# First group's weights split ahead, unit 0's rope in three pieces, later turns in units 4 and 6, and last values and routing in another order

**Profiler page.** How to read it: one execution, slowest core, us unless ns; L and a number is a source line. 1 busy time by engine, 2 the same in 40 slices (tenths; PEclk the granted TensorE clock), 3 DMA queues, 4 the chain that set the end, 5 groups by cost and what they waited for, 6 DMA issues and landing times.

```text
span 295.0 us, 6320 instructions
## 1 busy us (share of the span) xinstructions
PE 277.4 (94%) x2522; PEld 213.3 (72%) x2522; DVE 206.6 (70%) x357; ACT 163.8 (56%) x243; POOL 193.4 (66%) x149
## 2 busy tenths in 40 slices
PE   7698999949999999999999999999899999979995
PEld 7586777737777788777768777777677688758883
DVE  5899774495377968468796946699769395874543
ACT  2647976354755453455654344546534663658872
POOL 2325969938576849499395949528683865769882
PEclk9999999968999999999999999999999999999999
DMA  6980000000000000032000000000000000000101
GB/s 215 350 255 0 2 2 1 2 0 2 0 2 1 2 2 0 12 134 72 3 0 2 2 0 2 2 0 2 0 3 0 2 1 2 1 0 0 39 0 36
DMA packets 7613, 8.52 MB, mean 29 GB/s; under 512 B 912, under 2 KB 6432, under 8 KB 7328
## 3 DMA queue, kind: packets, MB, share of 16 engines
q1 hardware_dynamic: 7584, 8.12, 8.8%
HBM read 7.59 MB, written 0.52 MB: 28 GB/s over the span
## 4 chain that ended last, share of the span: by engine, by line
PE 64%; DVE 13%; POOL 12%; issue 6%; ACT 3%; DMA 1%; POOLq 1%; DVEq 0%; ACTq 0%
PE ps L448 17%; PE ps L467 17%; POOL w_split L1304 10%; PE ps L390 7%; PE ps L392 6%; PE ps L391 6%; PE ps L502 4%; PE ps L481 2%; PE ps L396 2%; DVE cT_all L918 2%; POOL rstd L1226 1%; PE ps L495 1%; DVE rope_s L945 1%; DVE ps L969 1%; DVE ps L950 1%
## 5 line engine op out<-in xcount | busy, mean ns | idle before, releaser
L1236 POOL TENSOR_TENSOR half_sum<-e_buf 128x512 f32<-128x512 f32 x64 | 88.0, 1396 | 64.9 <-DVE e_buf L964 64.9
L747 ACT ACTIVATE e_buf<-ps 128x1024 f32<-128x1024 f32 x64 | 64.0, 1027 | 67.3 <-PE ps L448 67.3
L964 DVE TENSOR_SCALAR e_buf<-e_buf 128x1024 f32<-128x1024 f32 x64 | 59.3, 951 | 33.5 <-ACT e_buf L747 33.5
L448 PE MATMUL ps<-q_sb,k_rot 32*128 32x256 f32 x1024 | 64.3, 387 | 3.0 <-DVE k_rot L1159 1.5
L448 PEld LDWEIGHTS ps<-q_sb,k_rot 32*128 32x128 f32 x1024 | 49.4, 184 | 14.5 <-issue 9.6
L467 PE MATMUL ps<-e_buf,v_sb 128*64 128x256 f32 x512 | 58.8, 382 | 0.0
L467 PEld LDWEIGHTS ps<-e_buf,v_sb 128*64 128x64 f32 x512 | 35.3, 137 | 21.5 <-issue 5.3
L1304 POOL TENSOR_TENSOR w_split<-e_buf,w_split 128x512 fp32r<-128x512 f32 x31 | 40.0, 1303 | 11.7 <-ACT w_split L869 8.4
L1244 POOL TENSOR_TENSOR key_sum<-half_sum 128x512 f32<-128x512 f32 x32 | 44.0, 1395 | 1.3
L1173 DVE TENSOR_TENSOR e_buf<-e_buf,ps 128x512 f32<-128x512 f32 x32 | 21.4, 685 | 18.5 <-ACT e_buf L863 12.4
L863 ACT ACTIVATE e_buf<-ps,b_sb 128x512 f32<-128x512 f32 x32 | 21.9, 688 | 7.7 <-PE ps L392 7.6
(11 more groups left out here) (128 smaller groups left out, 482.6 us busy)
## 6 DMA issues: line engine op xcount, KB each, us to landing
w_ffn_raw<-w_t SPq DMA_DIRECT2D x2, 1024.0 KB, 5.8
cT_all<-ctx_in SPq DMA_DIRECT2D x1, 768.0 KB, 8.1
e_buf<-wk SPq DMA_DIRECT2D x1, 512.0 KB, 3.9
e_buf<-wq SPq DMA_DIRECT2D x1, 512.0 KB, 4.6
e_buf<-wv SPq DMA_DIRECT2D x1, 512.0 KB, 5.9
o_sb<-consts SPq DMA_DIRECT2D x1, 512.0 KB
wo_sb<-wo SPq DMA_DIRECT2D x1, 512.0 KB
cT_all<-consts SPq DMA_DIRECT2D x1, 512.0 KB, 3.5
```

The costliest lines, as they stand in the source:

```text
L448: ins = mm(bank(h)[:, (kt % 2) * NQ:(kt % 2 + 1) * NQ], k_rot[rows, n % 2, half, kt * P:(kt + 1) * P], q_sb[rows, n % 2, half, :], start=( ...
L747: nc.scalar.activation(e_at(n, r)[:, 2 * i:2 * i + 2, :, :].rearrange("p h k q -> p (h k q)"), flat(ps[i][:, :, :]), ACT.Exp, scale=SCALE) ...
L964: v.tensor_scalar(e, e, E_MIN, E_MAX, ALU.max, ALU.min).then_inc(clip_done, 1)
L1236: ins = nc.gpsimd.tensor_tensor(half_sum[:, r, heads, :], e[:, heads, 0, :], e[:, heads, 1, :], ALU.add)
```

**Old kernel.**

| | before |
|---|---|
| median of 3 runs (lowest to highest) | 297.32 us (297.16 to 297.39) |
| profiled execution: its own time | 296.8 us |
| its span | 295.0 us |
| busy: PE / DVE / ACT / POOL | 277.4 / 206.6 / 163.8 / 193.4 us |
| chain that ended last | PE 64%, DVE 13%, POOL 12%, issue 6% |
| longest PE idle put down to one wait | 3.86 us, at 63.20 us |
| granted TensorE clock, slices 9 and 10 of 40 (59.0 to 73.8 us) | 0.6 and 0.8; 0.9 or more in all others |

**Reference program.**

```python
x = x + cross_attention(_layernorm(x), ctx)       # x (4, 256, 128), ctx (4, 512, 128)
x = x + moe_ffn(_layernorm(x))                    # 8 experts, two per token

# cross_attention: 16 heads of 64, fp32
q = layer_norm(latents) @ Wq
k, v = split(layer_norm(context) @ Wkv)
k = apply_rope(k, cos, sin)                       # keys only
attn = softmax(clip(q @ k^T * scale, -11, 11))
out = (attn @ v) @ Wo + bo

# moe_ffn
logits = x @ router_w^T;  top two, softmax of the two -> combine (T, 8)
hmid = gelu(x @ w1[e]^T + b1[e]);  y = hmid @ w2[e]^T + b2[e]
out = sum over e of combine[:, e] * y
```

**Patch.** In the fill only the columns of the first head group (256 of 1024) of the three weights are split ahead; the rest is split later, its low parts all on GpSimd. The first keys are computed in an order that takes the context's low part last, with five fewer warming matmuls ahead. The latents' high part moves from ScalarE to VectorE. Unit 0's rope goes in pieces of 128, 128 and 256 columns instead of two of 256, and its scores wait for one piece at a time. The statistics of batch 1's context go behind unit 1's rope, and the queries of unit 2 ahead of the values of unit 1. The turns of units 3 and 4 go to units 4 and 6, the shifts behind two clips, and the output bias to unit 4. In unit 14 the last exponentials go ahead of the value copies. In the expert stage the second routing is spread over three chunks, and its logits get a bank of their own.

```diff
-WARM = (24, 14)
+WARM = (24, 9)
+FIRST = GH * DH
+ROPE0 = ((0, P), (P, 2 * P), (2 * P, NK))
-TURN_UNIT = (1, 1, 2, 3, 4)
+TURN_UNIT = (1, 1, 2, 4, 6)
-BIAS_UNIT = 3
+BIAS_UNIT = 4
+        LOGITS_B = (4, 2)
...
             def keys(n):
                 b, g = divmod(n, G)
-                if g == 0:
+                if g == 0 and b:
                     pe.wait_ge(split_done, 2 * b + 2)
+                if n == 1:
+                    pe.wait_ge(rest_lo_done, 3)
...
+            def first_keys():
+                pe.wait_ge(w_lo_done, 2)
+                pe.wait_ge(c_hi_done, 1)
+                for half in range(2):
...
+                    mm(... w_split[WK_HI] ..., c_parts[:, 0, 0, :], start=True, stop=False)
+                    mm(... w_split[WK_LO] ..., c_parts[:, 0, 0, :], start=False, stop=False)
+                pe.wait_ge(split_done, 2)
+                for half in range(2):
...
+                    ins = mm(... w_split[WK_HI] ..., c_parts[:, 0, 1, :], start=False, stop=True)
+                ins.then_inc(k_filled, 1)
...
             def scores(n, r):
                 if r == 0:
-                    if n == 0:
-                        pe.wait_ge(rope0_half, 1)
-                    else:
+                    if n:
                         pe.wait_ge(rope_done, n + 1)
...
                 for kt in range(2 * r, 2 * r + 2):
+                    if n == 0 and r == 0:
+                        pe.wait_ge(rope0_part, kt + 1)
...
             def slot(n):                                  # TensorE
+                if n == 0:
+                    pe.wait_ge(q_done, 2)
+                    queries(2)
                 if n + 1 < UNITS:
                     values(n + 1, 0)
                     values(n + 1, 1)
...
-                    queries(n + 2)
+                    if n:
+                        queries(n + 2)
                     keys(n + 2)
...
             def slot(n):                                  # ScalarE
-                if n in (3, 4):
+                if n in TURN_UNIT[3:]:
+                    i = TURN_UNIT.index(n)
                     act.wait_ge(shift_done, 2)
...
+                if n == UNITS - 2:
+                    exps(n, 1, 1)
                 if n + 1 < UNITS:
                     values_out(n + 1, 0)
                     values_out(n + 1, 1)
-                exps(n, 1, 1)
+                if n != UNITS - 2:
+                    exps(n, 1, 1)
...
-            weight_hi(0)
+            weight_hi(0, 0, FIRST)
...
             context_hi(0)
-            act.wait_ge(affine0x, 1)
-            latents_hi(0)
-            weight_hi(1)
-            weight_hi(2)
+            weight_hi(1, 0, FIRST)
+            weight_hi(0, FIRST, INNER)
+            weight_hi(2, 0, FIRST)
             queries_out(0, FIRST_QUERY_B[0])
+            weight_hi(2, FIRST, INNER)
+            weight_hi(1, FIRST, INNER)
...
             def slot(n):                                  # VectorE
-                if n == 3:
-                    shifts(4, c_slot(2 * KT), 2 * KT)
                 if more:
                     rotate_sin(n + 1)
                     rotate_cos(n + 1)
...
                     rotate_sum(n + 1)
+                if n == 0:
+                    norm_stats([c_rows[:, t, :] for t in range(KT, 2 * KT)], c_slot(KT)).then_inc(var_done, 1)
                 clip(n, 0, 0)
                 clip(n, 0, 1)
+                if n == 3:
+                    shifts(4, c_slot(2 * KT), 2 * KT)
...
-            weight_lo(0)
+            first_weight_lo(0)
...
+            first_latents()
             dve.wait_ge(affine0, 1)
-            dve.wait_ge(affine0x, 1)
-            split_first()
-            weight_lo(1)
+            first_context_lo()
+            first_weight_lo(1)
             dve.wait_ge(in_rope, 32)
-            for r in range(2):
+            for i, (c0, c1) in enumerate(ROPE0):
...
             norm_stats([x_all[:, t, :] for t in range(QT, TT)], x_slot(QT), twice=True).then_inc(var_done, 1)
-            norm_stats([c_rows[:, t, :] for t in range(KT, 2 * KT)], c_slot(KT)).then_inc(var_done, 1)
...
                 if n == ROUTE_AT[1] + 1:                  # expert stage
                     route(1, "split")
+                if n == ROUTE_AT[1] + 2:
                     route(1, "weigh")
+                if n == ROUTE_AT[1] + 3:
+                    route(1, "spread")
...
-            pool.wait_ge(w_hi_done, 4)                    # GpSimd
-            nc.gpsimd.tensor_tensor(w_split[:, WV_LO:WV_LO + INNER], ...).then_inc(wv_lo_done, 1)
+            rest_lo(6, WV_HI, WV_LO, 2, 0, FIRST)
+            for odd in range(2):
+                rest_lo(5, WK_HI, WK_LO, 0, FIRST, INNER, ...)
+            rest_lo(8, WQ_HI, WQ_LO, 1, FIRST, INNER, ...)
+            rest_lo(8, WV_HI, WV_LO, 2, FIRST, INNER)
```

More of the change, by code:

```diff
@@ L218, in query_order @@
         def query_order(w):
-            return w.rearrange("p (g a i) -> p g a i", g=G, a=2)
+            return w.rearrange("p (g a i) -> p g a i", a=2, i=P)
         def query_order_raw(w):
-            return w.rearrange("p (g i a) -> p g a i", g=G, a=2)
+            return w.rearrange("p (g i a) -> p g a i", a=2, i=P)
         exp_raw = flat(cT_all[:, 0:2, :])
@@ L266, in build @@
         w_lo_done = sem("w_lo_done")
-        wv_lo_done = sem("wv_lo_done")
+        rest_lo_done = sem("rest_lo_done")
         sel_done = sem("sel_done")
@@ L290, in build @@
         rope_done = sem("rope_done")
-        rope0_half = sem("rope0_half")
+        rope0_part = sem("rope0_part")
         q_filled = sem("q_filled")
@@ L409, in keys @@
                 ins.then_inc(k_filled, 1)
+            def first_keys():
+                pe.wait_ge(w_lo_done, 2)
+                pe.wait_ge(c_hi_done, 1)
+                for half in range(2):
+                    at = half * P
+                    mm(ps[KEY_P][:, half, :], w_split[:, WK_HI + at:WK_HI + at + P], c_parts[:, 0, 0, :],
+                       start=True, stop=False)
+                    mm(ps[KEY_P][:, half, :], w_split[:, WK_LO + at:WK_LO + at + P], c_parts[:, 0, 0, :],
+                       start=False, stop=False)
+                pe.wait_ge(split_done, 2)
+                for half in range(2):
+                    at = half * P
+                    ins = mm(ps[KEY_P][:, half, :], w_split[:, WK_HI + at:WK_HI + at + P], c_parts[:, 0, 1, :],
+                             start=False, stop=True)
+                ins.then_inc(k_filled, 1)
             def queries(n, to=QUERY_B):
                 b, g = divmod(n, G)
+                if n == 1:
+                    pe.wait_ge(rest_lo_done, 4)
                 if g == 0:
@@ L424, in values @@
                 w = GH * DH
+                if n == 1:
+                    pe.wait_ge(rest_lo_done, 5)
                 if n:
@@ L530, in route @@
                     for i, t in enumerate(tiles):
-                        ins = mm(to[:, i * E:(i + 1) * E], hT[:, t * P:(t + 1) * P], router_sb[:],
+                        ins = mm(bank(LOGITS_B[r])[:, i * E:(i + 1) * E], hT[:, t * P:(t + 1) * P], router_sb[:],
                                  start=True, stop=True)
@@ L535, in route @@
                     pe.wait_ge(comb_done, r + 1)
+                    if r:
+                        pe.wait_ge(hT_lo_done, r + 1)
                     for i, t in enumerate(tiles):
@@ L543, in slot @@
                 if n == 0:
-                    pe.wait_ge(wv_lo_done, 1)
+                    pe.wait_ge(rest_lo_done, 1)
                     values(0, 0, FIRST_VALUE_B)
@@ L575, in slot @@
                 if n + 2 < UNITS:
-                    if n == 0:
-                        pe.wait_ge(q_done, 2)
                     for i in range(len(MORE)):
@@ L603, in _ @@
             keep_warm(WARM[1], 7)
-            pe.wait_ge(w_lo_done, 2)
-            keys(0)
+            first_keys()
             pe.wait_ge(w_lo_done, 3)
@@ L745, in exps @@
                     act.wait_ge(w_lo_done, 3)
-                    act.wait_ge(wv_lo_done, 1)
+                    act.wait_ge(rest_lo_done, 5)
                 nc.scalar.activation(e_at(n, r)[:, 2 * i:2 * i + 2, :, :].rearrange("p h k q -> p (h k q)"),
@@ L791, in slot @@
                     normalise_all([(x_rows[:, t, :], x_all[:, t, :], x_slot(t)) for t in range(2 * QT, TT)], norm_more[2])
-                if n in (3, 4):
+                if n in TURN_UNIT[3:]:
+                    i = TURN_UNIT.index(n)
                     act.wait_ge(shift_done, 2)
-                    normalise_all([(c_rows[:, t, :], c_rows[:, t, :], c_slot(t))
-                                   for t in range((n - 1) * KT, n * KT)], norm_more[n])
+                    normalise_all([(c_rows[:, t, :], c_rows[:, t, :], c_slot(t)) for t in range(*MORE[i][1:])], norm_more[i])
                 if n == 0:
@@ L828, in slot, with weight_hi @@
                     route(0, 2)
-            def weight_hi(i):
+            def weight_hi(i, c0, c1):
                 act.wait_ge(in_qkv[i], 16)
```

(63 more changed lines are left out.)

**Estimate beforehand.** TensorE was taken to hold most of the chain of waits. Gains of 1.9 (fill), 6.1 (unit 3), 1.3 (unit 14) and 0.7 us (experts) sum to 10.0, taking 297.3 to 287.3 us, range 285.3 to 290.3.

**Outcome.** Faster: a run takes 2.7% less time than it did.

| | before | after |
|---|---|---|
| median (lowest to highest) | 297.36 us (297.16 to 299.18) | 290.09 us (288.38 to 290.20) |
| ratio of the times, 95% interval | | 0.9731 (0.9686 to 0.9776) |
| profiled execution: time, span | 296.8, 295.0 us | 288.38, 286.6 us |
| busy PE / DVE / ACT / POOL | 277.4 / 206.6 / 163.8 / 193.4 us | 274.0 / 204.8 / 163.9 / 199.4 us |

The change makes the kernel 7.27 us faster in the median.

A forecast was written before the change was run, and what follows sets the result against it.

The forecast's parts named there:

- the experts: Expert stage: TensorE waits 1.27 us for combined weights; middle products between routing pieces feed GpSimd earlier, gaining 0.7 us.
- the fill: Kernel start: TensorE waits 0.93, 1.54 and 1.30 us; about half of the 3.77 us goes, gaining 1.9 us.
- unit 3: Between unit 3's scores and the next: 11.7 us shrinks to some 4.8, freeing 6.9 us, net 6.1 us.
- unit 14: Unit 14's scores wait 1.46 us for the last exponentials; putting these ahead of the value copies gains 1.3 us.
- The added turn in unit 6: Unit 6, attention: one more turn there costs about 0.8 us, taken off unit 3's freed 6.9 us.
- The way to a slower kernel: Units 4 and 6: each turn meets late normalised rows, costing 6.9 us with fallen clock; 301 us; slower 0.04.
- The clock's part: Unit 3: the clock line falls to 0.6 and 0.8, so idle is paid again in slow matmuls; no separate size.

**Why the prediction was right, and where its terms were not.**

The forecast was 287.3 us, with a range to 290.3; measured were 290.09 us, only 0.2 us inside the range. The way and the bulk were right. The gain came out 2.7 us smaller than the sum of 10.0, mainly because one of its four terms, the experts', had the wrong sign; the fill gave half of what was forecast, and unit 3 and unit 14 gave a little more.

**The main cause is unit 3.** The forecast said that TensorE waits 3.86 us there for normalised rows, that the lower clock makes it pay again, and that the stretch from unit 3's last scores to unit 4's first would go from 11.7 to 4.8 us. It went to 4.9 us. The length was taken from unit 2, where no output bias stands, so it was right although the forecast never named the move of the bias, the largest part of the gain; that is in part luck. Moving the two turns, the shifts and the output bias alone, with the rest of the kernel as before, took 290.45 instead of 297.23 us: 6.8 of the 7.3 us. The added turn in unit 6 was priced at 0.8 us and cost 0.4. The way to a slower kernel that the forecast named, that the turns in units 4 and 6 each meet late rows, did not come about: neither turn waits in the trace of after.

What the forecast did not see is why the rows were late. It put the gain down to the turn's place and to VectorE's order. The main cause is the output bias, a GpSimd instruction of 2.34 us: VectorE's shift of 8 elements, 0.17 us without it, took 2.30 us beside it, and both the rope and the normalising waited for the shift. With the output bias alone moved, the kernel before took 294.58 us, 2.6 us less, while moving the shifts alone gave 296.74 us, no difference that can be told. With the turns put back where they were, the changed kernel took 292.39 us, 2.3 us more. The Trainium skill's page "SBUF — State Buffer", section "Who interferes with whom", states that VectorE and GpSimd share a pair of SBUF ports under an exclusive lock that is held for the whole instruction; the shift's 2.30 us beside a 2.34 us bias agree.

What each of the three moves is worth can be read from the stretch between unit 3's last scores and unit 4's first in the profiled executions. It was 11.69 us before, 8.14 us with the bias alone moved, 7.67 us in the changed kernel with the turns put back, and 4.90 us in the changed kernel. So the bias gives 3.55 us, with the clock then staying up, which is the largest part. The turns' place gives 2.77 us, of which unit 6 takes 0.4 back. The shifts' place gives about 0.5 us once the bias is away; this last figure compares kernels that also differ elsewhere. The median shows less for the bias, 2.6 us: four of the six executions with it moved took 294.56 to 294.75 us at a mean granted clock of 0.992 to 0.994, against 293.22 us and 0.997 in the profiled one; that the clock fell in unit 3 in those four was not traced.

Moving the turns alone on the kernel before was not run. Its trace speaks against a gain as large: unit 4's rope, delayed by the shift, ends at 64.60 us there, 5.3 us after unit 3's scores, and TensorE needs it next. So the turns' 2.8 us hold only with the bias and the shifts moved. In unit 4 the bias lengthens two clips instead (4.37 us), for which TensorE does not wait.

**The clock's part.** The forecast said that the idle time in unit 3 is paid again in slow matmuls, without a price of its own. In the kernel before, filling the wait with matmuls that compute nothing, so that TensorE waited as long but never stood idle, took 295.40 us, 1.8 us less; the matmuls behind the wait ran at a granted clock of 1.0 (2.4 GHz) instead of 0.50 (1.2 GHz). The Trainium skill's page "TensorE: Matmul & The Clock Gate", section "HAM oscillation — how this bites in real kernels", says that a wait between matmul groups that is long enough makes the next group start at the low clock; the trace of before agrees, with 16 matmuls in 3.54 us behind the wait of 3.86 us, where 18 took 2.20 with the wait filled.

**The fill** was forecast at 1.9 us. At unit 1's first scores the kernel is 1.76 us ahead, at unit 2's only 0.91. The step that failed is that this lead would last. The second context's statistics went behind unit 1's rope, so the shift that needs them started at 25.89 instead of 25.59 us. ScalarE's normalising therefore started only 0.36 us earlier than before (27.16 instead of 27.52 us), and the copy of the weighed values, which stands behind it in ScalarE's order, 0.49 us earlier (33.78 instead of 34.27 us). TensorE, 1.76 us ahead by then, waited 0.81 us for that copy in unit 1. This is read from the two traces; no run put the statistics back. The shift and the normalising in the trace of after, and the wait:

```profile
25.89 1.23 DVE L964 SCALAR_TENSOR_TENSOR shift<-mv,rstd 128x10 f32<-128x10 f32 x1 [0.63 <-POOL rstd L1270]
...
27.16 0.88 ACT L739 ACTIVATE xT_all<-x_all,shift,rstd 128x128 f32<-128x128 f32 x2 [1.26 <-DVE shift L964]
...
33.78 0.57 ACT L790 COPY o_sb<-ps 128x512 f32<-128x512 f32 x1
...
34.50 0.41 PE L399 MATMUL ps<-ident,xT_all 128*128 128x128 f32 x2 [0.81 <-ACT o_sb L790]
```

**Unit 14** was forecast at 1.3 us for exponentials ahead of the value copies; the wait of 1.46 us is gone, and the lead grows by 1.5 us there. This was right.

**The experts** were the wrong term: a gain of 0.7 us was forecast, with no working for its size, since GpSimd would be fed earlier and "the weights come no earlier". The step that failed is that the weights would come no later either. Spread over three chunks, the routing has two middle products of 0.69 us in between, and two of its small instructions took 0.94 and 0.97 us beside GpSimd's work; TensorE's wait for the combined weights grew from 1.27 to 2.36 us. With the routing put back into one block that wait was 0.53 us and the changed kernel took 287.82 us, 2.3 us less than the 290.09 us. So spreading cost 2.3 us where 0.7 were to be won, an error of about 3 us that is by itself as large as the whole gap of 2.7. The fill's 1.0 us too little is made up by units 3 and 14, which gave 0.5 us more than forecast, and by the median of before, which lies 0.6 us above its profiled execution. In the profiled execution of after, the longer wait cost no more than itself. In the others the clock most likely fell behind it, and then a wait 1.1 us longer cost more than itself.

**What to carry to other kernels.**

When TensorE waits for a chain of small operations, look at what runs on GpSimd at that moment: a tiny VectorE instruction that takes as long as its GpSimd neighbour can be the real delay, and moving the neighbour to where nobody waits was the largest single gain here. Price a TensorE wait together with the matmuls behind it, since the clock may halve there. Breaking a serial block into pieces between other work may help that work, but it delays the block's own result; if an in-order engine waits for that result, count the delay.

**What the runs showed that was not expected.**

A TensorE wait of about the same length had different consequences: behind 2.36 us in the expert stage the clock stayed at 1.0 in one trace, behind 2.37 us at the same place it was 0.50 for about 3.4 us in another; behind 2.32 us in unit 3 it stayed up. And the split of the normalised rows in the expert stage, a VectorE subtraction beside GpSimd, took 1.29 us when both inputs came from SBUF (before) and 0.68 us when one came from PSUM, an edit of the change that the diff above leaves out.
